# Layer 0 attention: block sums of the keys beside the keys, scored with them, and two alternating buffers of y

### What does this kernel compute?

```python
k_cmp = k.reshape(b, nb, BS, H, HD).mean(axis=2)             # 8 blocks of 64 keys
s_cmp = einsum('bnhd,bmhd->bhnm', q, k_cmp) * scale          # 8 scores a query
p_cmp = softmax(where(cmp_mask, s_cmp, -1e30)) * cmp_mask.any(-1)
s_full = einsum('bnhd,bmhd->bhnm', q, k) * scale             # 512 scores a query
p_slc = softmax(where(causal & selected, s_full, -1e30))     # all 8 blocks are selected
p_swa = softmax(where(causal & (i - j <= 64), s_full, -1e30))
o = (p_cmp @ v_cmp) * g_cmp + (p_slc @ v) * g_slc + (p_swa @ v) * g_swa
out = o @ Wo                                                  # q, k rotated; g = sigmoid(x @ Wg)
```

### What does the change do?

The block sums lie in the eight columns in front of the keys, in one buffer. The products of query tiles 0, 1 and 2 take them along as eight more columns on the left; tile 3, whose scores fill a bank, has a product of its own for them in the second bank. The banks hold other tiles than before, and the small arrays of the block softmax have tiles 2 and 3 exchanged. The second bank waits for the sums, and VectorE makes them ahead of conditioning and output. ScalarE takes the block exponentials ahead of the last bank's. y has two whole buffers that exchange roles at each batch, the DMA between them is gone, and the batches are written out in place of the loop.

```diff
+    return {3: (0, 0), 2: (1, 2 * NBLK), 0: (2, NBLK), 1: (2, P + 2 * NBLK)}[j]
+BANK_TILES0 = ((0, (3,)), (1, (2,)), (2, (0, 1)))
+TILE_SLOT = (0, 1, 3, 2)
...
-        y16 = sb("y16", [P, 2, CC, T], F16)
-        ynext = sb("ynext", [P, 2, CC, T], F16)
+        y16 = [sb(f"y16_{i}", [P, 2, CC, T], F16) for i in range(2)]
...
-        qk = sb("qk", [P, 2, T])
-        ksum = sb("ksum", [P, NBLK])
+        q = sb("q", [P, T])
+        kk = sb("kk", [P, NBLK + T])
+        ksum = kk[:, 0:NBLK]
...
-            with eng.Fori(1, B - 1) as b:
+            for b in range(1, B):
...
-                def move_y(b):
-                    sp.wait_ge(s["vproj"], b * H0)
-                    sp.wait_ge(s["ylo"], b * CC + CC)
-                    sp.dma_start(y16[:], ynext[:]).then_inc(s["y_here"], 16)
...
                 def exps(g):
+                        if bank == 2:
+                            act.wait_ge(s["cmp_step"], g * CMP_STEPS + 2)
+                            act.activation(ec[:], sc2[:], ACT.Exp).then_inc(s["cmp_e"], 1)
                         for j in tiles:
...
-                    act.wait_ge(s["cmp_step"], g * CMP_STEPS + 2)
-                    act.activation(ec[:], sc2[:], ACT.Exp).then_inc(s["cmp_e"], 1)
...
                         if i == 2 and not final(b):
-                            act.wait_ge(s["y_here"], b * 16 + 16)
...
-                    pe.wait_ge(s["y_here"], b * 16 + 16)
+                    pe.wait_ge(s["ylo"], b * CC + CC)
...
-                def cmp_scores(g):
-                    pe.wait_ge(s["ksum"], g + 1)
-                    if not (isinstance(g, int) and g == 0):
-                        pe.wait_ge(s["of"], g)
-                    for j in range(TT):
-                        mm = pe.matmul(pso[:, j * NBLK:(j + 1) * NBLK],
-                                       qk[:, 0, j * P:(j + 1) * P], ksum[:], start=True, stop=True)
-                    mm.then_inc(s["cmp_ps"], 1)
...
-                            if scored and n == 0 and c == 1:
-                                cmp_scores(g - 1)
...
                 def scores(g):
                     pe.wait_ge(s["q_sb"], g * 2 + 2)
-                    for bank, tiles in BANK_TILES:
+                    for bank, tiles in BANK_TILES0:
+                        if bank == 1:
+                            pe.wait_ge(s["ksum"], g + 1)
                         for j in tiles:
-                            pe.matmul(cols(ps, j), qk[:, 0, j * P:(j + 1) * P], qk[:, 1, 0:P * (j + 1)],
+                            lead = NBLK if bank else 0
+                            pe.matmul(cols(ps, j, -lead), q[:, j * P:(j + 1) * P], kk[:, NBLK - lead:NBLK + P * (j + 1)],
                                       start=True, stop=False)
...
+                        if bank == 1:
+                            mm = pe.matmul(ps[1][:, 0:NBLK], q[:, 3 * P:4 * P], ksum, start=True, stop=True)
                         mm.then_inc(s["scores"], 1)
...
+                        if bank:
+                            slots = slice(4 - 2 * bank, 6 - 2 * bank)
+                            i = dve.scalar_tensor_tensor(out=sc[:, slots], in0=products[bank], scalar=1.0 / BLK,
+                                                         in1=cmask[:, slots], op0=ALU.mult, op1=ALU.add)
                         i.then_inc(s["nmax"], 1)
-                    dve.wait_ge(s["cmp_ps"], g + 1)
-                    dve.scalar_tensor_tensor(
-                        out=sc[:], in0=pso[:, 0:TT * NBLK].rearrange("p (t m) -> p t m", t=TT),
-                        scalar=1.0 / BLK, in1=cmask[:], op0=ALU.mult, op1=ALU.add).then_inc(s["sc"], 1)
...
+                        if i == 3:
+                            for m in range(2):
+                                wkv.dve_backward(dve, u1, b, c * LAYERS + 1, m)
+                        sum_keys(g)
                         if i == 2 and not final(b):
                             dve.wait_ge(wkv.s["num"], u + 1)
                             condition((b + 1) * CC + c, bn, c)
-                        if i == 3:
-                            for m in range(2):
-                                wkv.dve_backward(dve, u1, b, c * LAYERS + 1, m)
...
                             output(it - 1, i, b * CC if first else b * CC + CC)
-                        sum_keys(g)
                         softmax(b, g, c * G + i, between)
```

More of the change, by code:

```diff
@@ L74, with score_columns0 @@
 BANK_TILES = ((0, (3,)), (1, (2, 0)), (2, (1,)))
+def score_columns0(j):
+    return {3: (0, 0), 2: (1, 2 * NBLK), 0: (2, NBLK), 1: (2, P + 2 * NBLK)}[j]
+BANK_TILES0 = ((0, (3,)), (1, (2,)), (2, (0, 1)))
+TILE_SLOT = (0, 1, 3, 2)
 def turned_columns(m):
@@ L371, in layer0_attn @@
         rb = sb("rb", [P, 2, T])
-        qk = sb("qk", [P, 2, T])
-        ksum = sb("ksum", [P, NBLK])
+        q = sb("q", [P, T])
+        kk = sb("kk", [P, NBLK + T])
+        ksum = kk[:, 0:NBLK]
+        qk = (q[:], kk[:, NBLK:])
         v = sb("v", [P, 2, TT, D0])
@@ L399, in layer0_attn @@
             "const", "wraw", "w64", "whi", "w_ready0", "w_ready1", "w_kept0", "w_kept1", "rot", "wg_loaded", "wg64", "wg_hi", "wg_lo",
-            "x_loaded", "sig_step", "sig", "lsum", "inv", "yf", "yhi", "ylo", "y_here", "gates_raw", "gates_step",
+            "x_loaded", "sig_step", "sig", "lsum", "inv", "yf", "yhi", "ylo", "gates_raw", "gates_step",
             "gates_sig", "gates", "qproj", "cosed", "swapped", "roped", "q_sb", "ksum", "vproj", "v_sb", "scores",
-            "cmp_ps", "nmax", "sc", "expd", "cmp_step", "cmp_e", "coef", "p_step", "p", "turned", "t_sb", "pv", "of", "o_hi", "o_lo",
+            "nmax", "expd", "cmp_step", "cmp_e", "coef", "p_step", "p", "turned", "t_sb", "pv", "of", "o_hi", "o_lo",
             "wo_raw0", "wo_raw1", "wo64", "wo_hi", "wo_lo", "out_ps", "acc", "acc_loaded", "x1_stored", "zeroed")}
@@ L409, in cols @@
         def cols(t, j, lo=0, hi=None):
-            bank, c0 = score_columns(j)
+            bank, c0 = score_columns0(j)
             hi = P * (j + 1) if hi is None else hi
@@ L422, in wcols, with y_part @@
             return t[:, j, lo:] if len(t.shape) == 3 else t[:, lo:]
[L424 to L428, removed]
+        def y_part(b, part, c):
+            return y16[b % 2][:, part, bass.ds(c, 1), :].rearrange("p a n -> p (a n)")
         def wo_part(part, c):
@@ L465, in run @@
                     group(b, c, False, False)
-            group(B - 1, 0, True, True)
-            with eng.Fori(1, CC) as c:
-                group(B - 1, c, False, False)
             last()
@@ L594, in _, with y_low @@
                                    pattern=[[-1, 3 * BLK]], channel_multiplier=1).then_inc(s["const"], 1)
[L596 to L602, removed]
+                for slots, base, step in ((slice(0, 2), 0, P), (slice(2, 4), 3 * P, -P)):
+                    pool.affine_select(out=cmask[:, slots], in_=cmask[:, slots], compare_op=ALU.is_ge, fill=NEG,
+                                       base=base + 1 - BLK, pattern=[[step, 2], [-BLK, NBLK]],
+                                       channel_multiplier=1).then_inc(s["const"], 1)
+                    pool.affine_select(out=seen[:, slots], in_=seen[:, slots], compare_op=ALU.is_ge, fill=0.0,
+                                       base=base + 1 - BLK, pattern=[[step, 2]],
+                                       channel_multiplier=1).then_inc(s["const"], 1)
+                def y_low(b, c, n):
                     pool.wait_ge(s["yhi"], n + 1)
-                    pool.tensor_tensor(ynew(1, c, n), yf[:], ynew(0, c, n), ALU.subtract).then_inc(s["ylo"], 1)
+                    pool.tensor_tensor(y_part(b, 1, c), yf[:], y_part(b, 0, c), ALU.subtract).then_inc(s["ylo"], 1)
                 def o_low(g, group, i):
@@ L620, in rope @@
                     pool.wait_ge(s["roped"], g * 2 + n + 1)
-                    pool.tensor_tensor(qk[:, n, :], ra[:, n, :], rb[:, n, :], ALU.add).then_inc(s["q_sb"], 1)
+                    pool.tensor_tensor(qk[n], ra[:, n, :], rb[:, n, :], ALU.add).then_inc(s["q_sb"], 1)
                 pool.wait_ge(s["wg_hi"], 1)
@@ L630, in _ @@
                     if c == CC - 1:
-                        y_low(c, c)
-                        pool.wait_ge(s["ylo"], CC)
-                        pool.sem_inc(s["y_here"], 16)
+                        y_low(0, c, c)
                     pool.wait_ge(s["wo_hi"], c + 1)
@@ L645, in group @@
                         if i == 2 and not final(b):
-                            y_low(c, (b + 1) * CC + c)
+                            y_low(b + 1, c, (b + 1) * CC + c)
                         if i == 0 and (output_before or not first):
@@ L695, in y_invert, with y_high @@
                     act.activation(sg[:], sg[:], ACT.Exp, scale=-1.0).then_inc(s["inv"], 1)
-                def y_high(c, n):
+                def y_high(b, c, n):
                     act.wait_ge(s["yf"], n + 1)
-                    act.activation(ynew(0, c, n), yf[:], ACT.Copy).then_inc(s["yhi"], 1)
```

(64 more changed lines are left out.)

2 lines of the change are left out of this document (removed).

### What does the profiler show before the change?

How to read it: one execution, slowest core, us unless ns; L and a number is a source line. 1 busy time by engine, 2 the same in 40 slices (tenths; PEclk the granted TensorE clock), 3 DMA queues, 4 the chain that set the end, 5 groups by cost and what they waited for, 6 DMA issues and landing times. The chain is left out here.

```text
span 2479.1 us, 43101 instructions
## 1 busy us (share of the span) xinstructions
PE 2079.6 (84%) x14501; PEld 1300.0 (52%) x14501; DVE 1753.4 (71%) x3432; ACT 1340.7 (54%) x3199; POOL 1094.7 (44%) x756
## 2 busy tenths in 40 slices
PE   0578878899998999999998549994689888977999
PEld 0355545555655556666665435552456666553444
DVE  7788878788887888886676328873667768663770
ACT  4566655555555555555554414433676767665442
POOL 5565656555655556554444025643332313220440
PEclk9989989999999999999998659996889999989999
DMA  4232232221222212222111693436443424316110
GB/s 167 81 100 68 91 99 91 89 84 62 71 82 70 84 62 78 70 84 75 51 61 53 222 380 132 140 126 226 132 128 100 133 93 149 122 63 233 35 47 21
DMA packets 110457, 263.76 MB, mean 106 GB/s; under 512 B 10721, under 2 KB 39521, under 8 KB 107873
## 3 DMA queue, kind: packets, MB, share of 16 engines
q1 hardware_dynamic: 90752, 211.99, 25.5%
q10 hardware_dynamic: 16992, 41.43, 5.1%
q0 software_dynamic: 2560, 8.39, 0.9%
HBM read 179.46 MB, written 76.02 MB: 103 GB/s over the span
## 5 line engine op out<-in xcount | busy, mean ns | idle before, releaser
L831 PE MATMUL ps_q<-a_y,a_w 128*128 128x512 f16 x1536 | 355.4, 381 | 0.0
L617 POOL TENSOR_TENSOR a_rb<-a_rb,a_rot 128x512 f32<-128x512 f32 x129 | 186.8, 1448 | 307.8 <-ACT a_rb L730 307.8
L831 PEld LDWEIGHTS ps_q<-a_y,a_w 128*128 128x128 f16 x1536 | 149.4, 102 | 162.5 <-issue 3.9
L621 POOL TENSOR_TENSOR a_qk<-a_ra,a_rb 128x512 f32<-128x512 f32 x129 | 204.6, 1586 | 18.9 <-POOL a_rb L617 0.5
L258 DVE TENSOR_TENSOR_SCAN wkv_bwd<-wk_decay,wkv_tail,wkv_fwd 128x512 f32<-128x512 f32 x114 | 197.1, 1751 | 0.1
L881 PE MATMUL ps_g<-a_o,a_wo 128*128 (+1 forms) x768 | 177.8, 381 | 14.9 <-POOL a_o L608 12.5
L870 PE MATMUL ps_o<-a_tt_,a_v 128*128 128x512 f32 (+3 forms) x512 | 177.4, 494 | 11.6 <-ACT a_tt_ L748 10.0
L840 PEld LDWEIGHTS ps_v<-a_w,a_y 128*128 128x128 f16 x3072 | 176.9, 98 | 15.1
L848 PE MATMUL ps_s<-a_qk 128*128 128x512 f32 (+3 forms) x512 | 173.5, 461 | 13.2 <-POOL a_qk L621 13.2
L840 PE MATMUL ps_v<-a_w,a_y 128*128 128x128 f16 x3072 | 182.0, 219 | 0.0
L969 DVE TENSOR_REDUCE a_nmax<-ps_s 128x1 f32<-128x512 f32 (+3 forms) x256 | 124.7, 487 | 74.7 <-PE ps_s L850 68.3
(11 more groups left out here) (282 smaller groups left out, 4916.9 us busy)
## 6 DMA issues: line engine op xcount, KB each, us to landing
a_w<-wqkv_split SPq DMA_DIRECT2D x48, 768.0 KB, 4.5
scratch_numlog<-wkv_nl ACTq DMA_DIRECT2D x40, 512.0 KB, 2.9
wkv_kt<-in_fT ACTq DMA_DIRECT2D x58, 256.0 KB, 2.7
a_wraw<-in_wqkv SPq DMA_DIRECT2D x18, 768.0 KB, 5.7
wqkv_split<-a_w SPq DMA_DIRECT2D x17, 768.0 KB, 7.2
a_stacks<-qk_parts SPq DMA_DIRECT2D x96, 128.0 KB
gate_up<-in_gate_up SPq DMA_DIRECT2D x8, 1408.0 KB, 14.1
a_nlc<-scratch_numlog SPq DMA_DIRECT2D x18, 512.0 KB, 4.5
```

What stands on the lines that cost most here:

```text
L617: pool.tensor_tensor(rb[:, n, :], rb[:, n, :], rot[:, 2 * n + 1, :], ALU.mult).then_inc(s["roped"], 1)
L621: pool.tensor_tensor(qk[:, n, :], ra[:, n, :], rb[:, n, :], ALU.add).then_inc(s["q_sb"], 1)
L831: mm = pe.matmul(psq[n][:], w16[:, i % 2, wp, n, c, :], y16[:, yp, c, :], start=c + m == 0, stop=c == CC - 1 and m == 2)
```

### How long did it take before?

| what | value |
|---|---|
| time, median of 3 (lowest to highest) | 2483.01 us (2482.09 to 2485.26) |
| the profiled execution's own time | 2480.84 us |
| its span | 2479.1 us |
| granted clock of TensorE, mean | 0.926 |
| TensorE busy | 2079.6 us (84%) |
| VectorE busy | 1753.4 us (71%) |
| ScalarE busy | 1340.7 us (54%) |
| GpSimd busy | 1094.7 us (44%) |

### What was expected?

The prediction took TensorE and VectorE together to bound layer 0. It summed 39 us, less 4 for heads where VectorE gives less, and 8 for the batch starts to 43 us saved: 2440 us, between 2415 and 2463.

### Faster or slower?

New time over old: 0.9767, so faster.

| what | before | after |
|---|---|---|
| time, median of 4 runs each, us | 2484.14 | 2426.61 |
| ratio of after to before, 95% interval | | 0.9767 (0.9745 to 0.9789) |
| profiled execution, own time / span, us | 2480.84 / 2479.1 | 2426.77 / 2425.1 |
| granted clock, mean | 0.926 | 0.928 |

The account below looks back on a forecast made before the run.

Parts of the forecast that it names:

- the largest term: Layer 0, next head's projection: three of four block-sum products leave TensorE's queue, saving 0.6 us a head, 39 us.
- the batch starts: Between batches in layer 0: dropping the copy of y removes a 4.1 us wait and one like it, 8 us.
- 39 us less 4: Layer 0's heads: 39 us saved by moving the products, less 4 for heads in which VectorE gives less.
- both sides of the loop have to, or nothing comes of it: Layer 0's heads: softmax chain and TensorE must both shorten, by about 0.6 us a head, or nothing is gained.
- 64 heads: Layer 0: the saving of 0.6 us a head was taken over all 64 heads, 39 us.
- writing the batches out changes no work inside them: Layer 0's batch loop: writing the batches out changes no work inside them; no time was counted for it.
- The other side: Second bank, every head: TensorE stands 1.3 us, saves only 0.6, loses 64 times 0.7 us: 2528 us; slower had 0.05.
- the few tenths a head that were forecast: Softmax chain: ScalarE's last exponentials stand behind the block softmax's, costing a few tenths of a us in some heads.

### Why was the prediction right, and where it missed?

The prediction was 2440 us (2415 to 2463), and the kernel took 2426.6. Direction and range held, and the largest term came out near its size. The condition that the prediction put on that term did not hold, the loop was put at nothing and is worth 16.7 us, and the batch starts were sized for a wrong reason. The nearness of the largest term is in part luck.

**The main cause.** The block sums' part of the change gives most of the gain: three of their four products leave the projection and ride on the scores, VectorE no longer waits for them, and its order changes with them. With the batches written out and y in two buffers in both kernels, the time is 2465.1 us without the block sums' part and 2426.6 with it, 38.5 us less; the stretch of layer 0 is 40.8 us shorter. TensorE is busy 38.1 us less in that stretch, so nearly all of it is work taken off. The forecast for this part was 39 us less 4, from 0.6 us a head; TensorE's queue became 0.56 us a head shorter. But the same part gave only 21 us (2486.3 to 2465.4) while the batch loop and the copy of y were still there.

**The step that failed first: "both sides of the loop have to, or nothing comes of it".** The prediction said that the softmax chain and TensorE's queue had to shorten together. The runs showed that either is nearly enough. With VectorE's wait at the products' old place and ScalarE's old order put back on the changed kernel, it took 2440.3 us, 14 us more; with three small products on TensorE put back, 2437.4 us, 11 us more. So 25 and 28 of the 38.5 us stayed with only one side relieved. In one group of four heads at full clock the two cost 0.2 and 0.4 us, where the kernel without the block sums' part takes 2.9 us more (74.3 us against 71.3). Two things stay open. With the products put back VectorE was also busy 28.5 us less for the same operations, which hides some of their price. And the new order of VectorE's work and of the banks stood in both of these kernels; what it gives by itself was not tried.

**"64 heads" was too even.** In heads 4 to 11 of batch 0 nothing was gained: 177.8 us before, 177.0 after, with the granted clock at 0.92 and then 0.90. Of the 57.8 us of the stretch, 42.3 lie in batches 1 to 3 (881.0 to 838.7 us for their heads up to the last), 0.9 us a head, the loop's share included; 8.9 in the last group of batch 0, with the start of the next batch, and 5.8 in the first four heads. With the batches written out and two buffers of y in both kernels, batches 1 to 3 go from 872.7 to 838.7 us, 0.7 us a head: TensorE's 0.56 us of work, and some standing.

**The other step that failed: "writing the batches out changes no work inside them".** It changes no work, but time. Done alone it gave 16.7 us (2484.8 to 2468.1), and on top of the block sums it shortened layer 0 by 23.1 us, some 5 of which lie in heads whose code stands outside the loop in both kernels. With the loop, ScalarE stood 4.53 us at the jump back with nothing to wait for, where it later waited 0.79 us; TensorE then waited 3.51 us for its copies. With the block sums and the loop, TensorE itself stood 3.5 us there, and its next 24 products took 8.05 us instead of 5.34 at a granted clock of 0.67. The second group of four heads in each middle batch also became shorter, 76.1 to 73.4 us and 76.4 to 73.4, with VectorE busy 1.4 us less for the same operations; with the block sums in place the same two groups fell from 73.6 and 73.3 to 70.7. That VectorE's operations met GpSimd's at other moments is a reading of this, not shown.

**The batch starts.** The 8 us were put down to TensorE's two waits for the copied y. Only one of the three starts had such a wait (4.13 us); at another it was the loop, the third had none. The copy alone is worth some 3 us in the old kernel (2468.1 against 2465.1, inside the noise), and with the block sums in place 5 to 8 us of layer 0 around the first start, where the low clock after the wait counts too. TensorE's timeline in the kernel before at the first start:

```profile
439.70 2.10 PE L813 MATMUL ps_g<-a_wg,a_y 128*128 128x48 f16 x48 [4.13 <-DMA a_y<-a_ynext]
441.62 2.73 PE L831 MATMUL ps_q<-a_y,a_w 128*128 128x512 f16 x6
```

Six products that took 1.46 us elsewhere took 2.73 us after the wait, at a granted clock of 0.63 from 440 to 452 us: the prediction counted the wait and not the slow products behind it, its echo.

**The other side did not come.** TensorE's wait for late block sums, feared at 1.3 us in every head, came to 4.2 us in all. ScalarE's new order costs VectorE 8.8 us of waiting in 27 heads, the few tenths a head that were forecast; whether the old order alone would be better was not tried.

### What carries over to other kernels?

When two engines are nearly level and wait for each other, do not add up what each is relieved of: here either relief alone kept 25 to 28 of 38.5 us. Put the halves back one at a time, and look at whether the other engines stay as busy as they were before reading the result as a price. Count an idle stretch of TensorE with its echo: behind the 3.5 and 4.1 us seen here the products ran at the lower clock level for a while. A hardware loop with a long body is not free: look at what every engine does where it jumps back, for an idle time that ends in "issue".

### What did the runs show of the hardware?

- The jump back of a long loop: ScalarE 4.5 us and 4.4 us idle in the two traces with the batch loop, and 0.8 us (ended by its own earlier operation) at that place in the six traces with the batches written out. The inner loops over the groups of four heads have no such gap on it (0.3 us at most).
- Small operations of VectorE can take seven times their time beside GpSimd. In the kernel before, the product of 12 elements per partition takes 0.17 us, and 1.23 us when a GpSimd operation has just begun. VectorE:

```profile
521.39 0.17 DVE L989 TENSOR_TENSOR a_coef<-a_rsum,a_gate 128x12 f32<-128x12 f32 x1
```

in the kernel with the batches written out, and before:

```profile
524.80 1.23 DVE L992 TENSOR_TENSOR a_coef<-a_rsum,a_gate 128x12 f32<-128x12 f32 x1
```

with GpSimd, in the same trace, from 524.74 to 526.00:

```profile
524.74 1.26 POOL L187 TENSOR_TENSOR wkv_eukv<-wkv_euk,wkv_kt 128x512 f32<-128x512 f32 x1
```

  VectorE's operation ends at 526.03. The Trainium skill, "SBUF — State Buffer", section "Who interferes with whom", says that a VectorE operation with two inputs in this memory and a GpSimd operation that reads it lock each other out for a whole instruction; the trace agrees. This operation took more than 0.6 us in 17 of 64 heads before, in 13 with the batches written out, in 20 in the changed kernel, and in only 2 when the three small products were put back on it.
- More work on one engine, less on another: with the three small products put back on TensorE, VectorE's operations of layer 0 took 28.5 us less (999.1 to 970.7 us for the same 2237), 29 of them in the last step to the probabilities (163.7 to 134.5 us), while its backward scans took 8 us more (101.8 to 109.9). In heads 4 to 11 that kernel was 6.8 us faster than without the products, at a granted clock of 0.96 against 0.90, after 8.8 us lost in the first four. That the shifted queue made VectorE meet GpSimd less often fits the 2 long operations against 20, but no run isolates it, nor the clock's part in it.
